# Products of keys and values computed by GpSimd instead of VectorE, and the loops over batch-layers written out

**Profile.** How to read it: one execution, slowest core, us unless ns; L and a number is a source line. 1 busy time by engine, 2 the same in 40 slices (tenths; PEclk the granted TensorE clock), 3 DMA queues, 4 the chain that set the end, 5 groups by cost and what they waited for, 6 DMA issues and landing times.

```text
span 1900.4 us, 16154 instructions
## 1 busy us (share of the span) xinstructions
PE 1592.4 (84%) x4418; PEld 627.8 (33%) x4418; DVE 1734.9 (91%) x1966; ACT 544.0 (29%) x755; POOL 218.4 (11%) x168
## 2 busy tenths in 40 slices
PE   5898797887888888986989879788888888888699
PEld 2233342333333333332333334223333333333233
DVE  5999989999899988999889997999889999899982
ACT  2032231423223321332313223142223333132231
POOL 0011101110011100110001110111001110012000
PEclk9899898998999998998989989899899889898799
DMA  7355223551345413456135523455135641455611
GB/s 296 107 141 144 74 82 104 145 145 55 89 128 146 124 44 97 124 156 207 66 106 137 145 66 95 109 142 140 44 91 131 152 113 44 108 136 146 206 44 45
DMA packets 94593, 222.16 MB, mean 117 GB/s; under 512 B 7328, under 2 KB 7840, under 8 KB 88096
## 3 DMA queue, kind: packets, MB, share of 16 engines
q1 hardware_dynamic: 80144, 190.25, 36.3%
q10 hardware_dynamic: 14400, 31.46, 5.2%
HBM read 78.03 MB, written 12.58 MB: 48 GB/s over the span
## 4 chain that ended last, share of the span: by engine, by line
DVE 46%; issue 30%; PE 20%; DMA 2%; DVEq 1%; ACT 1%; SPq 0%; POOL 0%; ACTq 0%; POOLq 0%
DVE states L658 17%; DVE ring L667 10%; DVE ring L650 7%; PE work L810 5%; PE pbonus L885 4%; PE py L885 3%; PE py L895 2%; PE work L819 1%; DVE stats L694 1%; DVE stats L761 1%; DVE xr L685 1%; DVE rt L606 1%; PE py L918 1%; DVE xres L758 1%; DMA mw<-in_maa_w 1%
## 5 line engine op out<-in xcount | busy, mean ns | idle before, releaser
L658 DVE TENSOR_TENSOR_SCAN states<-wt,srow,ring 128x512 f32<-128x512 f32 x512 | 614.5, 1260 | 0.0
L650 DVE TENSOR_TENSOR ring<-ring,kt 128x1024 f32<-128x1024 f32 x256 | 300.7, 1214 | 30.9 <-issue 30.9
L558 POOL COPY states<-srow 128x4 f32<-128x4 f32 x128 | 190.3, 1487 | 1197.7 <-DVE ring L667 1195.0
L918 PE MATMUL py<-ring,cst 128*32 128x512 f32 x1024 | 166.7, 728 | 182.8 <-DVE ring L667 182.6
L667 DVE TENSOR_TENSOR ring<-states,rt 128x1024 f32<-128x1024 f32 x256 | 298.9, 1207 | 0.0
L810 PE MATMUL work<-xa,wa 128*128 128x512 f32 x264 | 145.1, 699 | 3.1 <-DVE xa L612 3.1
L810 PE MATMUL work<-mix_v,wa 128*128 128x512 f32 x264 | 123.6, 612 | 0.2 <-DVE mix_v L612 0.2
L810 PE MATMUL work<-mix_k,wa 128*128 128x512 f32 x264 | 122.3, 606 | 0.2 <-DVE mix_k L612 0.2
L819 PE MATMUL work<-wf,ya 128*128 128x512 f32 x256 | 119.8, 617 | 0.0
L819 PE MATMUL work<-wf,kk 128*128 128x512 f32 x256 | 117.6, 603 | 0.0
L918 PEld LDWEIGHTS py<-ring,cst 128*32 128x32 f32 x1024 | 21.4, 115 | 290.4 <-DVE ring L667 266.9
(11 more groups left out here) (112 smaller groups left out, 1906.6 us busy)
## 6 DMA issues: line engine op xcount, KB each, us to landing
ring<-vt SPq DMA_DIRECT2D x512, 256.0 KB
wf<-in_weights_f SPq DMA_DIRECT2D x35, 1024.0 KB, 9.8
wa<-in_weights_a SPq DMA_DIRECT2D x12, 1024.0 KB, 12.7
mix_k<-out ACTq DMA_DIRECT2D x8, 1024.0 KB, 11.5
out<-xres ACTq DMA_DIRECT2D x8, 1024.0 KB, 4.3
xres<-out ACTq DMA_DIRECT2D x8, 1024.0 KB, 5.2
mw<-in_maa_w SPq DMA_DIRECT2D x3, 1280.0 KB, 7.6
mix_k<-in_x ACTq DMA_DIRECT2D x1, 1024.0 KB, 6.5
```

The lines of the kernel that those rows point to most:

```text
L558: nc.gpsimd.tensor_copy(states[:, :, 0], srow[:, c, VG * q:VG * q + VG]).then_inc(column_ready.sem, 1)
L650: nc.vector.tensor_tensor(part, part, kt[:, h:h + 1].broadcast_to([P, 2, T]), ALU.mult).then_inc(kv_done.sem, 1)
L658: nc.vector.tensor_tensor_scan(states[:, i, 1:], wt[:, h], ring[:, s, i], srow[:, c, VG * q + i:VG * q + i + 1], ALU.mult, ALU.add).then_i ...
L918: ins = nc.tensor.matmul(py[c % 2][Q * i:Q * (i + 1), :], cst[:, REDUCE, Q * q:Q * (q + 1)], ring[:, j % SLOTS, i], start=q == 0, stop=q = ...
```

**Old kernel.**

| | before |
|---|---|
| time, median of 3 runs | 1903.81 us (1902.74 to 1905.13) |
| profiled execution, span | 1900.4 us |
| VectorE (DVE) busy | 1734.9 us, 91%, 1966 instructions |
| TensorE (PE) busy | 1592.4 us, 84%, 4418 matmuls |
| ScalarE (ACT) busy | 544.0 us, 29% |
| GpSimd (POOL) busy | 218.4 us, 11%, 168 instructions |
| chain that ended last | DVE 46%, issue 30%, PE 20%, DMA 2% |
| instructions | 16154 |

**Task.**

```python
xa = _ln(x, ln1_w, ln1_b)
sx = shifted(xa) - xa
t = tanh((xa + sx * maa_x) @ maa_w1)            # five mixes of 32
xw, xk, xv, xr, xg = (xa + sx * (maa_f + t_f @ maa_w2[f]) for f in w, k, v, r, g)
w = exp(-exp(time_decay + tanh(xw @ decay_w1) @ decay_w2))
r, k, v, g = xr @ Wr.T, xk @ Wk.T, xv @ Wv.T, silu(xg @ Wg.T)

def step(s, inp):
    k_l, v_l, w_l, r_l = inp
    a = k_l[..., :, None] * v_l[..., None, :]
    out = jnp.einsum('bhs,bhst->bht', r_l, faaaa * a + s)
    s_new = a + w_l[..., None] * s
    return (s_new, out)
_, outs = jax.lax.scan(step, s0, (k, v, w, r))
y = group_norm(outs) * gn_w + gn_b
x = x + y * g @ Wo.T
xc = _ln(x, ln2_w, ln2_b)                       # feed-forward half
x = x + sigmoid(xr2 @ fWr.T) * (square(relu(xk2 @ fWk.T)) @ fWv.T)
```

**Modification.** The hardware loops are written out in Python: eight batch-layers `n`, each wait on a constant, first and last turn without the work that isn't needed (`after`, `ahead`). The copies of x to the output at the start are gone, since `source(n)` reads x itself in the first layer. The key products go from VectorE to GpSimd, into the same slot of `ring`; GpSimd makes those of group j+1 after the state column of group j.

```diff
+            def products(n, j):
+                c, q = j // GROUPS, j % GROUPS
+                s, h = j % SLOTS, c % 2
+                if q == 0:
+                    pool.wait_ge(k_ready.sem, k_ready.at(n, c + 1))
+                pool.wait_ge(vb_in[s].sem, vb_in[s].at(n, (j // SLOTS + 1) * VG * 16))
+                for i in range(2):
+                    part = ring[:, s, 2 * i:2 * i + 2]
+                    nc.gpsimd.tensor_tensor(part, part, kt[:, h:h + 1].broadcast_to([P, 2, T]),
+                                            ALU.mult).then_inc(kv_done.sem, 1)
...
             root(0, 0)
-            with pool.Fori(0, LAYERS * B) as it:
-                for j in range(3 * GROUPS + 1):
-                    column(it, j)
-                root(it + 1, 0)
-                for j in range(3 * GROUPS + 1, NGROUP):
-                    column(it, j)
-                root(it, 1)
+            for n in range(N):
+                products(n, 0)
+                for j in range(NGROUP):
+                    column(n, j)
+                    if j == 3 * GROUPS and n + 1 < N:
+                        root(n + 1, 0)
+                    if j + 1 < NGROUP:
+                        products(n, j + 1)
+                root(n, 1)
...
-            def group(it, j):
+            def group(n, j):
                 c, q = j // GROUPS, j % GROUPS
                 s, h = j % SLOTS, c % 2
                 if q == 0:
-                    dve.wait_ge(k_ready.sem, k_ready.at(it, c + 1))
-                dve.wait_ge(vb_in[s].sem, vb_in[s].at(it, (j // SLOTS + 1) * VG * 16))
-                for i in range(2):
-                    part = ring[:, s, 2 * i:2 * i + 2]
-                    nc.vector.tensor_tensor(part, part, kt[:, h:h + 1].broadcast_to([P, 2, T]),
-                                            ALU.mult).then_inc(kv_done.sem, 1)
+                    dve.wait_ge(k_ready.sem, k_ready.at(n, c + 1))
                 if q == 0:
-                    dve.wait_ge(w_ready.sem, w_ready.at(it, c + 1))
+                    dve.wait_ge(w_ready.sem, w_ready.at(n, c + 1))
                 if j > 0:
-                    dve.wait_ge(rs_ready.sem, rs_ready.at(it, 2 * j))
+                    dve.wait_ge(rs_ready.sem, rs_ready.at(n, 2 * j))
+                elif n > 0:
+                    dve.wait_ge(xr2_ready.sem, xr2_ready.at(n - 1, CT))
                 for i in range(VG):
-                    dve.wait_ge(kv_done.sem, kv_done.at(it, 2 * j + i // 2 + 1))
+                    dve.wait_ge(kv_done.sem, kv_done.at(n, 2 * j + i // 2 + 1))
                     nc.vector.tensor_tensor_scan(states[:, i, 1:], wt[:, h], ring[:, s, i],
...
-            nc.vector.memset(xr2[:], 0.0).then_inc(xr2_ready.sem, 1)
-            nc.vector.memset(kk[:], 0.0).then_inc(kk_ready.sem, 1)
             nc.vector.memset(hid2[DD + DM:], 0.0).then_inc(zeros_ready.sem, 1)
-            nc.vector.memset(gate[:], 0.0).then_inc(xk2_ready.sem, 1)
...
+            for n in range(N):
+                after = n > 0
+                ahead = n + 1 < N
...
+                dve.wait_ge(reduced.sem, reduced.at(n, NGROUP - 1))
+                if ahead:
+                    mix(n + 1, 0, CT + 2)
+                ynorm(n, CT - 1)
```

More of the change, by code:

```diff
@@ L36, with turn_jobs @@
 NCONST = 5
+N = LAYERS * B
 WORK = 4
[L41 to L50, removed]
+def turn_jobs(n):
+    after = n > 0
+    ahead = n + 1 < N
+    jobs = [("w", n, 1), ("v", n, 1), ("k", n, 1), ("r", n, 1)]
+    if after:
+        jobs += [("fk", n - 1, 2), ("fk", n - 1, 3)] + [("fr", n - 1, t) for t in range(TT)]
+    jobs += [("w", n, 2), ("v", n, 2), ("k", n, 2), ("r", n, 2), ("g", n, 0)]
+    jobs += [("w", n, 3), ("v", n, 3), ("k", n, 3), ("r", n, 3), ("g", n, 1), ("g", n, 2)]
+    if after:
+        jobs += [("fv", n - 1, t) for t in range(TT)]
+    jobs += [("g", n, 3)] + [("wo", n, t) for t in range(TT)]
+    if ahead:
+        jobs += [("w", n + 1, 0)]
+    jobs += [("xc", n, c) for c in range(CT)]
+    if ahead:
+        jobs += [("v", n + 1, 0), ("k", n + 1, 0)]
+    jobs += [("fk", n, 0), ("fk", n, 1)]
+    if ahead:
+        jobs += [("r", n + 1, 0)]
+    return jobs
+JOBS = [("w", 0, 0), ("v", 0, 0), ("k", 0, 0), ("r", 0, 0)]
+for n in range(N):
+    JOBS += turn_jobs(n)
+JOBS += [("fk", N - 1, 2), ("fk", N - 1, 3)] + [("fv", N - 1, t) for t in range(TT)]
+INDEX = {job: i for i, job in enumerate(JOBS)}
 MIX_ORDER = [(f, c) for f in (BW, BV, BK) for c in range(CT)] + [(f, c) for c in range(CT) for f in (BR, BG)]
@@ L147, in build @@
         side = [py[0], pbonus]
-        full = [flag(f"work_full{b}", PER_BANK[b], primed=1) for b in range(WORK)]
+        full = [flag(f"work_full{b}") for b in range(WORK)]
         side_full = [flag(f"side_full{b}", len(SIDE) // 2) for b in range(2)]
         consts_in = flag("consts_in")
-        gates_passed = flag("gates_passed")
         power_ready = flag("power_ready")
@@ L157, in build @@
         vectors_f_in = flag("vectors_f_in", 16)
-        slot_in = [flag(f"wf_in{i}", 2 * 16, primed=16 * i) for i in range(2)]
+        slot_in = [flag(f"wf_in{i}", 2 * 16) for i in range(2)]
         batch_done = flag("batch_done", TT)
-        bonus_ready = flag("bonus_ready")
+        bonus_ready = flag("bonus_ready", CT)
         home = flag("home", 16)
         xn_in = flag("xn_in", 16)
-        xres_in = flag("xres_in", 16, primed=16)
+        xres_in = flag("xres_in", 16)
         stats_done = [flag(f"stats_done{i}", TT) for i in range(2)]
@@ L213, in build @@
         last_fr = flag("last_fr", TT)
[L214 to L232, removed]
+        READ = {"w": (exp_done, CT), "v": (v_ready, CT), "k": (k_ready, CT), "r": (r_ready, CT), "g": (gate_ready, CT),
+                "xc": (xc_ready, CT), "fk": (relu_done, CT), "wo": (xatt_ready, TT), "fr": (rr_ready, TT), "fv": (gated_done, TT)}
+        SIDE_READ = {("xa", c): (xa_ready, c + 1) for c in range(CT)}
         for i, job in enumerate(MIXES):
-            LEFT[job] = mterm_done, i + 1
@@ L235, in build, with source @@
-        LEFT["maa_hidden",] = hid_ready, 1
-        LEFT["hidden2",] = hid2_ready, 1
+            SIDE_READ[job] = mterm_done, i + 1
+        SIDE_READ["maa_hidden",] = hid_ready, 1
+        SIDE_READ["hidden2",] = hid2_ready, 1
         out_t = out.rearrange("b (i p) c -> b p i c", p=P)
         x_t = x.rearrange("b (i p) c -> b p i c", p=P)
-        def bank(it, job):
-            return work[START[job] if it is None else BANK[job]]
+        def source(n):
+            return (x_t if n < B else out_t)[n % B]
@@ L245, in side_bank, with bank, take @@
+        def bank(job):
+            return work[INDEX[job] % WORK]
         def side_bank(job):
             return side[SIDE_BANK[job]]
[L248 to L259, removed]
+        def take(engine, job):
+            engine.wait_ge(full[INDEX[job] % WORK].sem, INDEX[job] // WORK + 1)
@@ L291, in _ @@
             load_attention(0)
+            load_f(0, WO)
             load_f(0, FK)
[L293 to L305, removed]
-                        if j == 1:
[L307 to L312, removed]
+            sp.dma_start(vf[:], vectors_f[0]).then_inc(vectors_f_in.sem, 16)
@@ new lines, in _ @@
+            for n in range(N):
+                if n > 0:
+                    sp.wait_ge(xatt_ready.sem, xatt_ready.at(n - 1, TT))
+                    load_f(n - 1, FR)
+                for j in range(NGROUP):
+                    c, q = j // GROUPS, j % GROUPS
+                    if q == 0:
+                        sp.wait_ge(v_ready.sem, v_ready.at(n, c + 1))
+                    if n > 0:
+                        if j == 1:
+                            sp.wait_ge(xc_ready.sem, xc_ready.at(n - 1, CT))
+                        if j == SLOTS and n % B == 0:
+                            sp.wait_ge(xr2_ready.sem, xr2_ready.at(n - 1, CT))
+                            sp.dma_start(vf[:], vectors_f[n // B]).then_inc(vectors_f_in.sem, 16)
@@ L313, in _ @@
                         if j == GROUPS + 3:
-                            sp.wait_ge(relu_done.sem, relu_done.at(it, 2))
-                            pass_gate(sp)
-                            load_f(before, FV)
+                            sp.wait_ge(relu_done.sem, relu_done.at(n - 1, CT))
+                            load_f(n - 1, FV)
                         if j == 2 * GROUPS + 1:
-                            take(sp, it, ("fr", TT - 1))
-                            pass_gate(sp)
-                            load_f(layer, WO)
@@ L321, in _ @@
[L321 to L337, removed]
+                            take(sp, ("fr", n - 1, TT - 1))
+                            load_f(n, WO)
@@ new lines, in _ @@
+                    if j >= SLOTS:
+                        sp.wait_ge(reduced.sem, reduced.at(n, j - SLOTS + 1))
+                    for i in range(VG):
+                        sp.dma_start(ring[:, j % SLOTS, i], spread(c, VG * q + i)).then_inc(vb_in[j % SLOTS].sem, 16)
+                if n > 0:
```

(341 more changed lines are left out.)

600 lines of the change are left out of this document (194 added, 406 removed).

**Forecast.** VectorE sets the pace, and GpSimd's products take turns with it on an SBUF path. 1904 + 313 - 60 + 20 - 45 - 30 = 2102 us, put at 2090 us, range 1950 to 2230.

**After the run.** The edit cost 8.5% of the run time.

The changed kernel takes 2064.94 us (median of 4 runs, 2064.11 to 2065.47) against 1903.28 us of the kernel before on the same chip: a ratio of 1.0847, 95% interval 1.0831 to 1.0862. It is 8.5% slower.

What follows compares the result with a forecast made beforehand.

Steps and rivals of the forecast that it cites:

- The blocking, read from small copies: GpSimd and VectorE's two-SBUF-input instructions: one engine at a time holds an SBUF path, so products move before or between VectorE's instructions.
- The size of a GpSimd product: One wide GpSimd key product: estimated at 2.4 us, twice VectorE's 1.21 us, with no such product in the trace.
- 614 us of products in: Key products on GpSimd: 256 x 2.4 = 614 us come in, against 301 us taken out, +313 us.
- 60 us hidden: Group work that reads PSUM or stands between VectorE's instructions: may hide some 60 us of GpSimd's products.
- 20 us of hand-overs between the engines: Hand-overs between the engines: add about 20 us.
- 301 us taken out: VectorE's key products: moving them takes 300.7 us off VectorE, counted as 301 us in the sum.
- Written-out ends and constant waits: Loop ends: skipped mixing ahead and idle first-turn feed-forward work save about 45 us; constant waits cut 30 us of issue gaps.
- The other side: Scans leave every other cycle to GpSimd, products run under them, TensorE's load with waits sets about 1670 us; faster 17%.

**Why the prediction was right.**

The change was forecast to be slower, 2090 us in a range of 1950 to 2230, and 2064.9 us was measured. Direction, cause and size held. Inside the sum three terms were off and partly cancelled: the part of GpSimd's time that doesn't lengthen VectorE's was put at 60 us and was 133, the waits between the engines were put at 20 us and were 50, and taking the key products off VectorE was put at 301 us and gave back about 282. The main cause is that a wide GpSimd product and a VectorE instruction with two SBUF inputs run nearly one after the other. GpSimd's 256 products therefore sit inside VectorE's scans: 512 scans went from 614.5 to 1012.9 us busy (1260 to 2037 ns each), with VectorE's own 300.7 us of key products gone. That it is neither a dependency nor the shared tiles was shown by a kernel that leaves the keys out of the recurrence while GpSimd makes the same number of products on a tile of its own, for which no scan waits: its scans took 1985 ns, against 1264 ns with no products at all, and the kernel 2023 us against 1663. That the two engines take turns on a path into SBUF is read from timelines: instructions with one operand in PSUM keep their time beside a product, those with two in SBUF don't.

The Trainium skill, SBUF — State Buffer, section SBUF: two separate sides, calls the pair of ports that the two engines share "an **exclusive lock**, not a bandwidth split", held for a whole instruction, also against VectorE instructions with two SBUF inputs. The traces agree in the main: a scan of 1.26 us grew to 3.30 us behind a product, and operations with a PSUM operand stayed at 0.67 us beside one. They differ in two details, and there the measurement decides: two products and four scans that would take 9.46 us one after the other took 8.91 us, and 40 copies of 128x4 on GpSimd, issued 0.03 us after a scan had begun, took 0.19 us and weren't held up.

Point by point:

- *The blocking, read from small copies.* Before the change, GpSimd's copy of 128x4 took 2.16 us beside VectorE products and 0.19 us beside work on PSUM. That reading held for wide products, and in the other direction too: VectorE is held up by GpSimd just as GpSimd is by VectorE.
- *The size of a GpSimd product, assumed at 2.4 us* as twice VectorE's 1.21. The fastest took 2.33 us. The mean of 2.96 us in the profile includes its turns of waiting, so it isn't the price of the work. The Trainium skill, GPSIMD Engine Reference, 3.1 Elementwise — side-by-side cycle accounting, gives 4497 ns for an addition of 2048 float32, so as an estimate 2.25 us for 1024; the trace's 2.33 us agrees.
- *614 us of products in, 60 us hidden, 20 us of hand-overs between the engines.* That is 574 us put into VectorE's time. Set against the kernel with the loops alone written out, scans grew by 398.0 us, receptance products by 14.4, two mixing additions by 17.2 and 13.9, residual additions by 17.2, the product of receptances and keys (`rk`) by 2.0, together 462.7 us, and VectorE waited 49.9 us for products. So 513 us came in. The prediction named 574 and was 61 us too high. Of 256 x 2.33 = 596 us of product time 133 us didn't lengthen VectorE's instructions. Summed over the timeline, products lay about 34 us beside instructions that read PSUM and 44 us beside an idle VectorE; the latter is seen again in the 49.9 us of waits. The other 55 us or so are in the turns themselves: in a group of four scans and two receptance products a product of 2.33 us costs VectorE 2.05 to 2.12 us. These rows show such a group with two products beside it, 11.20 us (the next one took 11.07), and one in the kernel with the loops alone, 6.97 us:

```profile
862.15:873.35 11.20, 6.65 (x20) 2.27 (x20) 11.16 (x7) 8.55 (x11) 6.47 (x3) 1.00 0.42 129
```

```profile
727.18:734.15 6.97, 6.97 (x7) 0.97 0.51 139
```

- *The waits.* The 49.9 us are 17 waits at fixed places of a batch-layer: 2.3 to 2.4 us each at its ninth group, three times also at the tenth, and 3.8 us at the fourteenth, whose products stand on GpSimd behind the root of the next layer norm. The last kind is seen at 961.26 in the timeline after, where the wait ends with the first product:

```profile
957.57 1.01 POOL L506 TENSOR_TENSOR rstd<-vareps,power 128x4 f32<-128x4 f32 x1 [14.02 <-DVE negmean L549]
958.65 0.20 POOL L508 TENSOR_TENSOR offset<-negmean,rstd 128x4 f32<-128x4 f32 x1
958.81 4.66 POOL L525 TENSOR_TENSOR ring<-ring,kt 128x1024 f32<-128x1024 f32 x2
961.26 6.66 DVE L614 TENSOR_TENSOR_SCAN states<-wt,srow,ring 128x512 f32<-128x512 f32 x2 [3.77 <-POOL ring L525]
```

- *301 us taken out.* Right in instruction time, not quite in span: 513 us came in and the move cost 231, so some 282 us were given back. Set against the kernel with the loops alone, VectorE's busy time rose by 179.9 us, where 462.7 - 301.1 makes 161.6. Neighbouring instructions of VectorE overlap: a pair of products that begins at 724.91 and takes 2.35 us is followed by its scan at 727.18, 0.08 us before its end, so a pair taken out gives back about 2.27 us, which explains 10 of the 18 us. The rest wasn't taken apart.
- *Written-out ends and constant waits, put at 45 + 30 us.* With this half of the change alone the kernel took 1833.5 us against 1904.2, so 70.7 us. VectorE's busy time fell by 46.1 us and its issue gap of 30.9 us before the key products went to zero. The prediction put that gap down to waits on computed values. Its six parts, 5.1 to 5.3 us each, all stand before the first key product of a turn and nowhere inside a turn, where such waits are as many. So they belong to the loop's going round; what in it takes the time isn't shown by any run here.
- *The other side, about 1670 us if the products had run under the scans.* It didn't come, since wide products didn't run under the scans, but its time was well placed: without any key products the kernel takes 1662.7 us. TensorE's load as the limit isn't shown by that: it was busy 1466.2 of 1660.9 us there, and VectorE waited 86.7 us for the broadcast copies.

Why the whole is slower can be told in one line: 70.7 us gained by the written-out loops, 231 us lost by the move.

**What to carry to other kernels.**

Before moving elementwise work from a loaded VectorE to GpSimd, look at what VectorE will run meanwhile. If those instructions read two tensors in SBUF, most of GpSimd's duration is added to VectorE's. Here a product of 2.33 us added 1.78 us and took only 1.1 us off VectorE (282 us for 256), so the move lost. Instructions with a PSUM operand weren't lengthened by a product beside them (0.67 us with and without). A tiny GpSimd instruction whose duration jumps with what VectorE is doing (0.19 or 2.16 us for the same copy) gives this away in the trace before anything is built. And a change of two parts should be timed in parts: the loops alone were 3.8% faster, and the other half hid it.

**What was not expected of the hardware.**

- The turns aren't always taken alike. In the stretch shown of the changed kernel a waiting wide product got in after one scan each time. In the kernel before, a waiting small copy stayed out over the end of the first of two products of VectorE and came in after the second: it was issued at 784.32 and ended at 786.48, with the pair running from 784.08 to 786.43. All 64 copies that were issued during a first key product stayed out at least to the end of the second. Why they didn't get in between isn't shown by any run here.
- GpSimd's column copies became shorter in the changed kernel, 451 ns in the mean against 1487 (L515 and L558 of the pages). VectorE now starts a scan as they are issued and no longer a pair of products, and the two in the timeline at 862.18 and 873.38, each issued 0.03 us after a scan, took 0.19 us. A copy issued 0.08 us after a scan took 1.18 us in the kernel before (issued 871.11, scan at 871.03). Hundredths of a microsecond seem to decide, but not by order alone: in the kernel without key products 29 copies issued 0.03 us after a scan took 0.19 us, while seven issued 0.02 us after one took 1.23. Why isn't shown.
- TensorE's matmuls were longer in the slower kernels with no change to them: granted clock 0.888 over the span after, 0.933 with the loops alone, 0.954 without key products, with TensorE busy 1574.8, 1517.3 and 1466.2 us for the same 4224 matmuls. It was idler in the slower kernels and got the lower clock. Their times don't rest on that: VectorE's waits for TensorE add up to 86 us in the changed kernel, 92 us with the loops alone and 97 us without key products.
